# A re-ordered front, half of S from the adjacency's bytes, and contiguous wide operands in a graph-attention kernel

**Profile.** The page is one execution under the profiler, slowest core; times in us unless marked ns, Lnnn a source line. Parts: engine busy times, 40 slices in busy tenths (PEclk is TensorE's granted clock), DMA queues, the critical chain, the costliest instruction groups (busy, mean ns, idle before and its releaser), DMA issues.

```text
span 754.9 us, 23645 instructions
## 1 busy us (share of the span) xinstructions
PE 729.7 (97%) x10788; PEld 534.2 (71%) x10788; DVE 529.4 (70%) x754; ACT 460.0 (61%) x370; POOL 198.3 (26%) x199
## 2 busy tenths in 40 slices
PE   9998898999999999999999989999999999999997
PEld 4433798999999999999899987444444444444443
DVE  2563979799999999999999982899652233343434
ACT  0498799999999999999989911555331111000000
POOL 3357113444233434233452200333200000111011
PEclk9999999999999999999999999999999999999999
DMA  8796666655566565566555431222000000011111
GB/s 310 312 374 242 80 81 79 69 63 73 66 82 69 76 67 70 72 83 69 68 69 69 23 80 30 56 57 70 15 1 0 1 1 0 15 43 42 43 43 42
DMA packets 29394, 58.55 MB, mean 78 GB/s; under 512 B 3376, under 2 KB 11824, under 8 KB 27248
## 3 DMA queue, kind: packets, MB, share of 16 engines
q0 software_dynamic: 9216, 8.39, 20.7%
q1 hardware_dynamic: 18288, 45.39, 17.8%
q10 hardware_dynamic: 1792, 3.28, 1.3%
HBM read 77.89 MB, written 4.33 MB: 109 GB/s over the span
## 4 chain that ended last, share of the span: by engine, by line
PE 81%; ACT 8%; DVE 6%; DMA 2%; issue 2%; ACTq 0%; SPq 0%; POOL 0%; POOLq 0%; DVEq 0%
PE pb L1153 29%; PE pb L1096 20%; PE pb L1070 13%; PE pb L1102 4%; PE pb L1104 4%; ACT big L421 3%; PE pb L973 3%; ACT adjT L411 3%; PE pb L1123 2%; PE pb L1079 2%; PE pb L1099 2%; DMA big<-in_adj_turned 1%; DVE seq L872 1%; DVE rows L843 1%; DMA rows<-a_rows 1%
## 5 line engine op out<-in xcount | busy, mean ns | idle before, releaser
L421 ACT ACTIVATE big<-rows,room 128x2048 int8<-128x2048 f32 x179 | 340.6, 1992 | 4.5 <-DMA rows<-a_rows 4.3
L1096 PE MATMUL pb<-room,big 128*128 128x132 f16 x2712 | 182.0, 222 | 0.5 <-issue 0.5
L1096 PEld LDWEIGHTS pb<-room,big 128*128 128x128 fp8e4 x2712 | 165.5, 97 | 0.7 <-issue 0.7
L617 DVE TENSOR_TENSOR big<-big,adjT 128x512 uint32<-128x512 uint32 (+1 forms) x199 | 151.7, 808 | 5.8 <-ACT big L421 5.7
L1070 PE MATMUL pb<-room,adjT 128*128 128x66 f16 x3616 | 117.2, 194 | 4.8 <-issue 4.7
L1070 PEld LDWEIGHTS pb<-room,adjT 128*128 128x128 fp8e4 x3616 | 114.7, 97 | 5.4 <-issue 5.4
L1153 PE MATMUL pb<-big,S 128*128 128x512 f16 x512 | 110.7, 379 | 0.0
L1153 PE MATMUL pb<-big,adjT 128*128 128x512 f16 x496 | 107.2, 379 | 0.0
L612 DVE TENSOR_SCALAR big<-rows,negb 128x2048 uint8<-128x2048 f32 x77 | 98.6, 1292 | 0.2 <-DMA rows<-a_rows 0.2
L1153 PEld LDWEIGHTS pb<-big,S 128*128 128x128 fp8e4 x512 | 50.1, 98 | 60.7 <-issue 0.6
L1153 PEld LDWEIGHTS pb<-big,adjT 128*128 128x128 fp8e4 x496 | 48.5, 98 | 58.5
(11 more groups left out here) (131 smaller groups left out, 793.6 us busy)
## 6 DMA issues: line engine op xcount, KB each, us to landing
big<-in_adj_turned SPq DMA_DIRECT2D x16, 1024.0 KB, 7.9
rows<-a_rows SPq DMA_DIRECT2D x60, 256.0 KB, 4.0
S<-in_adj_turned POOLq DMA_DIRECT2D x32, 128.0 KB, 5.1
S<-in_adj POOLq DMA_DIRECT2D x32, 128.0 KB, 5.0
room<-in_x SPq DMA_DIRECT2D x16, 256.0 KB, 2.6
out<-room SPq DMA_DIRECT2D x15, 256.0 KB, 2.0
seq<-in_x_turned SPq DMA_DIRECT2D x2, 1024.0 KB, 13.5
rows<-in_L_gnn_W_seq SPq DMA_DIRECT2D x4, 256.0 KB, 4.8
```

What stands on the lines that cost most here:

```text
L421: act.activation(masks[:, slot, t, :].bitcast(i8), rows[:, 1 - slot, :], ACT.Relu, bias=steepb[:, t, bass.ds(h, 1)], scale=STEEP).then_inc ...
L617: dve.tensor_tensor(m, m, adjT[:, t0:t1, :].bitcast(u32), ALU.bitwise_and).then_inc(masked, t1 - t0)
L1096: last = pe.matmul(bank[:, at:at + GC], mask.bitcast(fp8), by_kind(k, jb), start=False, stop=stop, skip_group_check=True)
```

**Timings so far.**

| what | value |
|---|---|
| measured time, median of 3 | 752.35 us (751.18 to 753.89) |
| the profiled execution's own time | 756.75 us |
| its span | 754.9 us |
| TensorE busy | 729.7 us (97%) |
| VectorE busy | 529.4 us (70%) |
| ScalarE busy | 460.0 us (61%) |
| GpSimd busy | 198.3 us (26%) |
| granted TensorE clock | 0.997 |

**Computes.**

```python
# layer 0: attention, H = 16 heads of DH = 32
seq = (x @ W_seq).reshape(N, H, DH)
scores = score1[:, :, None] + score2[:, None, :]          # einsum of seq with a1, a2
scores = leaky_relu(scores, 0.2) + (1.0 - adj)[None] * -65500.0
hidden = einsum('hij,jhd->ihd', softmax(scores, -1), seq).reshape(N, D_IN)
h = elu(hidden @ W_out + b_out)
x = layernorm(x + h)
# layer 1: Coefficient2 = adj, A = adj
a = (adj + adj.T) * 0.5 + eye
dinv = a.sum(1) ** -0.5
y = adj @ (dinv[:, None] * a * dinv[None, :]) @ x
x = layernorm(x + y)
```

**Modification.**

- Wide operands: the values lie in memory as (part, kind, column). The mask products now read them in that order, 132 or 66 columns in one run, and the sums in PSUM take this order. Before, they were read by kind first, in four runs of 33, or written in two runs. The slope products read two runs, as before, and now also write two runs.
- S: VectorE makes the adj^T half of S8 from adjT's bytes by a shift and an "and" on 16-bit words; GpSimd's zeroing of S8 and 32 of the 64 accumulating transfers are gone (two instead of four per head).
- Front: VectorE makes all 16 compares of head 0 (before: 13, ScalarE 3). Of head 1, ScalarE makes 14 compares instead of 15. ScalarE converts blocks 0 to 3 of the adjacency ahead of its first other work. TensorE adds the last rows before projections 14 and 15. Values of blocks 8 to 15 are made by VectorE in two parts (before: 12 to 15 in one), and the slopes of head 0 start with the first 12 blocks for two groups.

```diff
-FRONT_PIECES = 8
-PER_HEAD = 4
-NACT0 = 3
-NACT1 = 15
+FRONT_PIECES = 4
+PER_HEAD = 2
+NACT1 = 14
-QCUTS = [0, 4, 8, 12]
+QCUTS = [0, 4, 8]
+VCUTS = [8, 12, 16]
...
 # GpSimd
-            pool.memset(S8[:, :, :].rearrange("p b n -> p (b n)").bitcast(fp32), 0.0).then_inc(s_zero, 1)
...
             def piece(n):
-                side, b, c = (near_v, adj_v)[n // (2 * NB)], n // 2 % NB, n % 2
+                b, c = n // 2, n % 2
                 at = slice(c * (N // 2), (c + 1) * (N // 2))
+                pool.wait_ge(s_half, b + 1)
                 if n:
                     pool.wait_ge(s_both, 16 * n)
-                pool.dma_start(S8[:, b, at], side[b][:, at], accum_op=ALU.add).then_inc(s_both, 16)
+                pool.dma_start(S8[:, b, at], adj_v[b][:, at], accum_op=ALU.add).then_inc(s_both, 16)
...
 # ScalarE
-            near(0)
-            near(1)
+            for b in range(4):
+                near(b)
...
             near(15)
-            act.wait_ge(rows_in[0], 16 * RQ)
-            compare(1, 0, 0)
-            seq_out(14)
             act.wait_ge(sums_mm, 4)
             act.activation(sums16, pb[SUM_BANK][:, :], ACT.Copy).then_inc(sums_ok, 1)
...
+            seq_out(14)
             seq_out(15)
-            for t in range(1, NACT0):
-                compare(1, t, 0)
...
 # VectorE
+            def half_sums(b0, b1):
+                for b in range(b0, b1):
+                    dve.wait_ge(near_ok, b + 1)
+                    dve.tensor_scalar(S8[:, b, :].bitcast(u16), adjT[:, b, :].bitcast(u16), 3, 0x0101,
+                                      ALU.logical_shift_right, ALU.bitwise_and).then_inc(s_half, 1)
...
+            half_sums(0, 4)
...
-            whole_rows(0, NDVE0)
+            whole_rows(0, NB)
+            half_sums(4, 12)
+            last_values(0)
+            half_sums(12, NB)
+            dve.wait_ge(s_half, NB)
             filled(0)
-            last_values()
-            for c in range(1, NG):
-                filled(c)
+            filled(1)
+            last_values(1)
+            filled(2)
+            filled(3)
...
 # TensorE
             add_rows(8, 12)
-            project(14, 0, KB)
-            project(15, 0, 2)
             add_rows(12, NB)
+            project(14, 0, 2)
             pe.wait_ge(sums_ok, 1)
             pe.wait_ge(seq_ok, FIRST)
             for c in range(4):
                 pe.matmul(pb[S_BANK + c][:, :], pick[:, c, :], sums16, start=True, stop=True).then_inc(fill_mm, 1)
-            project(15, 2, KB)
+            project(14, 2, KB)
+            project(15, 0, KB)
...
+            def sums_of(k, ib, kind):
+                return bass.AP(psum, (NG * k + ib // IPB) * CH + (ib % IPB) * IW + kind * C, [[8 * CH, P], [VC, 2], [1, C]])
...
+                        pe.matmul(sums_of(k, ib, 0), adjT[:, jb, ib * P:(ib + 1) * P].bitcast(fp8), one_kind(k, jb, 0),
+                                  start=False, stop=False, skip_group_check=True)
...
                             if i < WIDE and jb >= own:
-                                last = pe.matmul(bank[:, at:at + GC], mask.bitcast(fp8), by_kind(k, jb),
+                                last = pe.matmul(bank[:, at:at + GC], mask.bitcast(fp8), vals[:, k, jb, 0:GC],
                                                  start=False, stop=stop, skip_group_check=True)
...
                             elif jb >= own:
-                                pe.matmul(narrow, mask.bitcast(fp8), by_kind(k, jb)[:, :, 0, :],
+                                pe.matmul(bank[:, at:at + VC], mask.bitcast(fp8), vals[:, k, jb, 0:VC],
                                           start=False, stop=False, skip_group_check=True)
-                                last = pe.matmul(narrow, mask.bitcast(fp8w), by_kind(k, jb)[:, :, 1, :],
+                                last = pe.matmul(bank[:, at:at + VC], mask.bitcast(fp8w), vals[:, k, jb, VC:GC],
                                                  start=False, stop=stop, skip_group_check=True)
```

More of the change, by code:

```diff
@@ L19 @@
 COMP = 2
-FRONT_PIECES = 8
-PER_HEAD = 4
-NACT0 = 3
-NDVE0 = NB - NACT0
-NACT1 = 15
-NDVE1 = NB - NACT1
+FRONT_PIECES = 4
+PER_HEAD = 2
+NACT1 = 14
 LOW = 2.0 ** 11
@@ L37 @@
 i8 = mybir.dt.int8
+u16 = mybir.dt.uint16
 u32 = mybir.dt.uint32
@@ L51 @@
 WARM = 7
-SEQ_BANK = [0, 1, 3, 4, 5, 6, 2] + [b % 2 for b in range(FIRST, NB)]
+SEQ_BANK = [0, 1, 3, 4, 5, 6, 2] + [b % 2 for b in range(FIRST, NB - 1)] + [2]
 SUM_BANK, S_BANK, AB_BANK = 2, 3, 7
@@ L176, in build @@
         near_full = sem("near_full")
-        s_zero = sem("s_zero")
+        s_half = sem("s_half")
         s_code = sem("s_code")
@@ L201, in build @@
         high_ok = sem("high_ok")
+        first_vals = sem("first_vals")
         vals_ok = sem("vals_ok")
@@ L357, in _ @@
             pool.wait_ge(built, 8 * Q)
-            pool.sem_inc(vals_ok, 1)
-            pool.wait_ge(s_zero, 1)
+            pool.sem_inc(first_vals, 1)
             def piece(n):
-                side, b, c = (near_v, adj_v)[n // (2 * NB)], n // 2 % NB, n % 2
+                b, c = n // 2, n % 2
                 at = slice(c * (N // 2), (c + 1) * (N // 2))
+                pool.wait_ge(s_half, b + 1)
                 if n:
                     pool.wait_ge(s_both, 16 * n)
-                pool.dma_start(S8[:, b, at], side[b][:, at], accum_op=ALU.add).then_inc(s_both, 16)
+                pool.dma_start(S8[:, b, at], adj_v[b][:, at], accum_op=ALU.add).then_inc(s_both, 16)
             def weighted(h):
@@ L426, in late @@
                 act.wait_ge(joined_ok, heads)
-                act.activation(by_bank(Rl[:, :, :]), sums(k, C), ACT.Copy, scale=1.0 / VLOW).then_inc(low_ok, 1)
+                act.activation(by_bank(Rl[:, :, :]), sums(k, VC), ACT.Copy, scale=1.0 / VLOW).then_inc(low_ok, 1)
             def last_late(k, g):
                 act.wait_ge(group_done, H * NG + g + 1)
-                act.activation(Rl[:, IPB * g:IPB * (g + 1), :], sums(k, C)[:, g, :, :], ACT.Copy, scale=1.0 / VLOW)\
+                act.activation(Rl[:, IPB * g:IPB * (g + 1), :], sums(k, VC)[:, g, :, :], ACT.Copy, scale=1.0 / VLOW)\
                    .then_inc(low_ok, 1)
@@ L444, in _ @@
                 act.dma_start(a_dram[:, c * CH:(c + 1) * CH], abrow[2 * H * c:2 * H * c + H, :]).then_inc(arow_out, 16)
-            near(2)
             for b in range(2, 7):
@@ L451, in _ @@
                 act.dma_start(rows[:, 0, at], a_dram[0:1, at].broadcast_to((P, N // RQ))).then_inc(rows_in[0], 16)
-            near(3)
             near(4)
+            near(5)
             seq_out(7)
@@ L458, in _ @@
             act.activation(up[:, :, :], Wt[:, :, 0, 0:H], ACT.Exp, scale=ALPHA - 1.0).then_inc(e_ok, 1)
-            near(5)
             near(6)
+            near(7)
             seq_out(8)
-            near(7)
+            near(8)
             seq_out(9)
-            near(8)
             near(9)
+            near(10)
             seq_out(10)
-            near(10)
+            near(11)
             seq_out(11)
-            near(11)
             near(12)
+            near(13)
             seq_out(12)
-            near(13)
             near(14)
@@ L620, in whole_rows @@
                 for t in range(t0, t1):
-                    own_compare(1, NACT0 + t, 0)
+                    own_compare(1, t, 0)
+            def half_sums(b0, b1):
[3 more added lines that the diff above has]
+                                      ALU.logical_shift_right, ALU.bitwise_and).then_inc(s_half, 1)
             def filled(c):
@@ L636, in first_cut, with last_values @@
                 dve.tensor_tensor(m, m, adjT[:, :, at].bitcast(u32), ALU.bitwise_and).then_inc(first_masked, 1)
[L638 to L646, removed]
+            def last_values(n):
+                b0, b1 = VCUTS[n], VCUTS[n + 1]
+                dve.wait_ge(seq_ok, b1)
+                dve.memset(seq[:, b0:b1, :, DH:C], 1.0).then_inc(last_ones, 1)
+                dve.wait_ge(last_ones, n + 1)
+                w, hi = Wt[:, b0:b1, :, :], vals[:, 0, b0:b1, 0:VC]
+                dve.tensor_tensor(w, seq[:, b0:b1, 0:1, :].broadcast_to((P, b1 - b0, 2, C)),
+                                  vv[:, :, b0:b1, 0:1].rearrange("p k b o -> p b k o").broadcast_to((P, b1 - b0, 2, C)),
                                   ALU.mult).then_inc(weighted_ok, 1)
-                dve.wait_ge(weighted_ok, 1)
+                dve.wait_ge(weighted_ok, n + 1)
                 dve.tensor_scalar(hi, w.rearrange("p b k c -> p b (k c)"), 1.0 / VLOW, None, ALU.mult).then_inc(high_ok, 1)
-                dve.wait_ge(high_ok, 1)
-                dve.scalar_tensor_tensor(vals[:, 0, b0:, VC:GC], hi, -VLOW, w.rearrange("p b k c -> p b (k c)"),
+                dve.wait_ge(high_ok, n + 1)
+                dve.scalar_tensor_tensor(vals[:, 0, b0:b1, VC:GC], hi, -VLOW, w.rearrange("p b k c -> p b (k c)"),
                                          ALU.mult, ALU.add).then_inc(vals_ok, 1)
@@ L661, in _ @@
             dve.wait_ge(rows_in[0], 16 * RQ)
-            whole_rows(0, NDVE0)
```

(88 more changed lines are left out.)

**After the run.** New time over old: 0.9934, so faster.

| | median | runs | ratio to the kernel before, 95% interval |
|---|---|---|---|
| before | 752.37 us | 20 | |
| after | 747.54 us (744.10 to 754.27) | 20 | 0.9934 (0.9912 to 0.9956) |
| before, beside it again | 755.87 us | 12 | |
| after, again | 747.75 us (745.45 to 753.93) | 8 | 0.9898 (0.9863 to 0.9933) |

The change made the kernel faster by 4.8 us in the first comparison and by 8.1 us in the second. The kernel after took the same time in both; the kernel before did not. The profiled executions are single ones: 756.75 us before (4.4 us above its median) and 748.43 us after, spans 754.9 and 746.6 us. So their difference of 8.3 us shows where time goes, but it is larger than the first pair of medians.

A forecast was written before the change was run, and what follows sets the result against it. The prediction took the front's chain to the second row load and head 1's compares, then TensorE's 22.93 us a head, as bounds; 4.5 + 6 + 2 = 12.5 us, taken as 11 with ScalarE close behind: 741 us, 734 to 749.5.

The forecast's parts named there:

- the front (4.5 us): Front up to head 1's compares: row load about 2.5 us sooner plus one compare fewer, 1.9 us; together about 4.5 us.
- the layout (6 us): Steady heads, TensorE's pace: cheaper mask products, perhaps 0.4 us a head arriving beside ScalarE; 6 us over 14 heads.
- the transfers (2 us): Halved accumulating transfers free GpSimd, on which VectorE waited 17.0 us, mostly slack; perhaps 2 us come back.
- the 3 ns forecast: Wide mask products in the heads: about 60.5 ns for 132 columns should fall to about 57.5 ns.
- the rival: Four-run read costs nothing, slopes' scattered writes cost 1.4 ns on 3,616, VectorE's front work delays masks; about 756 us; slower 0.08.
- The row load about 2.5 us sooner: Front: compares leave ScalarE's chain, row sums and fill precede projections 14 and 15, four blocks convert early; second load 2.5 us sooner.
- One compare fewer is 1.9 us: Front, ScalarE's compares for head 1: one of 15 fewer saves 28.51/15 = 1.9 us.
- VectorE's additions are off the path: VectorE's three compares, sixteen byte operations and extra values go mostly into the page's fourth slice, where it is 3 tenths busy.

**Why the prediction held its direction and missed its size.**

The prediction was 741 us with a range of 734 to 749.5, a gain of 11.4 us. Measured were 747.54 us and a gain of 4.8 us (752.37 to 747.54), 8.1 us in a second comparison. Direction and range held; the size was more than twice the first measurement. That the range held is partly luck: the front (4.5 us) and the layout (6 us) were put too high, the transfers (2 us) too low, and the errors cancelled in part.

The main cause of the gain is the halving of GpSimd's accumulating transfers. With that part alone on the kernel before, the time fell from 755.58 to 748.19 us, ratio 0.9890 (0.9846 to 0.9934), while the whole change measured 0.9934 and 0.9898. Most of it comes from the attention heads, as the eight profiled executions show: with 64 transfers beside the heads, 13 heads lost 4.7 to 5.2 us to gaps of TensorE; with 32 they lost 0.0 to 0.5 us, whatever the layout and the front were. The rest lies ahead of the heads and is seen in single executions only.

What TensorE stops for can be read from the traces: blocks of its own instructions that come late. The stop below (kernel before, timeline of TensorE) lies in the middle of a run of slope products; the second view is the line of the instruction queue between 368.6 and 369.6 us.

```profile
369.11 1.03 PE L1070 MATMUL pb<-room,adjT 128*128 128x66 f16 x28
371.13 1.03 PE L1070 MATMUL pb<-room,adjT 128*128 128x66 f16 x28 [0.99 <-issue]
```

```profile
q8 instruction: 1, 0.02, 5.6%
```

The page has 84 such packets of 16 KB, 1.38 MB, in either kernel, about one for every 128 of the 10,788 products. In the three profiled executions with 64 transfers TensorE stops 17 times in the 13 heads without anything that the profile names. All 17 stops lie where one block of about 128 products ends, several at the same product in two kernels, and each ends 1.3 to 1.6 us after the next packet has landed (here at 369.55 us). With 64 transfers a packet begins to move 1.1 to 1.3 us after TensorE began the block before it (medians of the heads), with 32 transfers 0.2 to 0.7 us. The Trainium skill, page "Runtime: NRT & Kernel Launch", section "Instruction fetch mechanics", says that an engine's instructions come by DMA in 16 KiB blocks through a queue of their own, and that crossing a block is mostly hidden. The trace agrees: with 32 transfers one stop of this kind is left in the 13 heads of five executions, beside the one that all eight have in head 15. Why the packets begin later stays open; a DMA share of 0.58 instead of 0.35 fits, and no run isolates it.

- **"Perhaps 2 us come back" from the transfers: mis-sized, and for the wrong reason.** I read VectorE's 17.0 us of waiting for GpSimd's product as the cost and called most of it slack. The part alone was worth 7.4 us. VectorE's wait did go to 0.0, but TensorE's lost time did not hang on it: nearly all of TensorE's waits in the heads are "issue", waits for nothing that the profile shows. The rows that should have priced the term were the uneven head lengths. One head took 22.93 us, as I quoted, but the mean over 13 heads was 303.5/13 = 23.3 us. I took a head without stops (an undisturbed one) for the pace, so 5 us of gaps were in no term of my sum.
- **"0.4 us a head arrives, 6 us over 14 heads" from the layout: mis-sized.** The layout alone changed an undisturbed head from 22.94 to 22.77 us, 2.4 us over 14 heads, and the kernel by 0.9956 (0.9926 to 0.9987), 2.1 us by medians. That the old order, read in four runs of 33 columns, costs time was right in kind: 14 wide products fell from 0.85 to 0.82 us, about 2 ns each, against the 3 ns forecast. What the sum left out I had put into the rival alone: the slopes now write two runs in PSUM. With the slopes written in one run again a head took 22.59 us, so this write costs 22.77 - 22.59 = 0.18 us a head, half of what the mask products gained (22.94 - 22.59 = 0.35). Over the head's 256 products of this kind that is 0.18/256 = 0.7 ns each, half of the 1.4 ns that the rival put it at without a row. The Trainium skill, page "PSUM — Partial Sum Buffer", section "Specifications (TRN2)", says that any non-contiguous access pattern slows matmuls significantly. The trace agrees in direction; in size it is 0.7 of about 31 ns for two runs of 33 columns.
- **"The row load about 2.5 us sooner": wrong.** It is released when the last projection ends. That was at about 77 us before, and at 78.0 to 82.6 us in the four profiled executions with the new front (blocks 0 to 3 converted early, the last row sums ahead of projections 14 and 15), against 75.4 to 77.2 us in the four with the old one. ScalarE converts four blocks early, but then stands idle 4.24 us in its queue until the score rows have gone through DRAM, so the last block is ready 2.6 us earlier and no more (68.8 instead of 71.4 us in the profiled pair). TensorE, which is asked for the last row sums before projections 14 and 15, waits for that block 2.50 us (up to 4.02 in the others) and has 16 projection records left behind it instead of 4. I counted the wait that was removed and not the work that was moved behind another wait. The clock made it worse: in the three executions that waited 3.33 to 4.02 us, TensorE then ran stretches of 4 to 6 us at a mean granted clock of 0.50 to 0.58, so mostly at the lower of its two levels (1.2 instead of 2.4 GHz), and the row load came at 80.9 to 82.6 us; behind the wait of 2.50 us it kept 1.00, and the load came at 78.0.
- **"One compare fewer is 1.9 us": right.** Head 1's compares took 26.61 instead of 28.51 us. With the later start this leaves 0.7 us. The rest of the 2.3 us by which head 2 started earlier in the profiled pair was no part of the plan: VectorE's last cut for head 1 took 0.69 us instead of 2.26 (below).
- **VectorE's additions are off the path: right.** The sixteen byte operations took 6.7 us in all, mostly in time in which VectorE had stood idle before, and the first fill started only 0.7 us after its input was ready (73.5 and 72.9 us).

What the front is worth in the whole stays open. Alone it measured 0.9965 (0.9932 to 0.9998), 1.2 us by medians. Taken out of the whole change, it left 748.11 us beside 747.75, no difference that these runs can show. Nothing here speaks for the 4.5 us of the forecast, though the interval alone does not exclude it. In the six executions without it the mean granted clock ran from 0.989 to 0.996 and the time from 749.89 down to 744.36 us, so time and clock moved together over 5.5 us, more than the difference looked for. The three parts (layout 0.44%, transfers 1.10%, front 0.35%, each alone) add up to 1.89%, more than the 0.66% and 1.02% measured for the whole. They share one set of runs of the kernel before, 3.2 us above its first median, and a sum of three counts that difference three times. Moving a conversion ahead of ScalarE's wait for the score rows was not tried.

**What to carry to other kernels.**

Price a steady stage by its mean period over many rounds, not by one clean round: the difference (here 23.3 against 22.94 us) is a term of its own, and a background stream of transfers can be what it hangs on, without any engine's wait naming it. Waits for nothing visible that return every so many instructions are worth holding against the packets of the instruction queue. When work is moved ahead of a wait, follow what is then left behind that wait. When an operand's order in memory is changed, price the write side of every product that shares the accumulator: here it took back half of the gain.

**What was not expected of the hardware.**

A VectorE cut of two operands took 2.26 us in the kernel before, beside a product of GpSimd's, and 0.69 us in the kernel after, where that product started later (timelines; first the kernel before, VectorE and GpSimd, then the kernel after):

```profile
114.38 2.26 DVE L617 TENSOR_TENSOR big<-big,adjT 128x512 uint32<-128x512 uint32 x1 [1.20 <-ACT big L421]
...
113.73 2.35 POOL L373 TENSOR_TENSOR Wt<-seq,vv 128x1056 f32<-128x1056 f32 x1
```

```profile
113.67 0.69 DVE L610 TENSOR_TENSOR big<-big,adjT 128x512 uint32<-128x512 uint32 x1 [1.20 <-ACT big L420]
...
117.52 2.02 POOL L372 TENSOR_TENSOR Wt<-seq,vv 128x1056 f32<-128x1056 f32 x1 [4.93 <-DVE room L725]
```

The cut ended at 116.64 us, just after GpSimd's product (116.08). The Trainium skill, page "SBUF — State Buffer", section "Who interferes with whom", says that a VectorE instruction with two SBUF inputs contends with a GpSimd instruction that reads SBUF and that the loser blocks for the whole instruction; the trace agrees with that. GpSimd's products themselves went from 4502 to 2093 ns in the mean; why is not shown.

After a wait of 3.33 us in the front, TensorE was granted a lower clock: the whole change's second profiled execution, stretch by engine, then granted clock, DMA share and GB/s:

```profile
66.00:72.00 6.00, 2.67 (x34) 0.67 (x32) 5.99 (x11) 5.08 (x8) 5.56 (x6) 1.00 0.26 109
72.00:76.00 4.00, 4.00 (x10) 1.53 (x7) 2.70 (x8) 0.60 (x1) 1.81 (x3) 0.58 0.17 4
```

Busy 2.67 of 6 us in one stretch, it ran the next at a mean of 0.58, so mostly at 1.2 instead of 2.4 GHz; four projection records took 3.55 us there, and 1.98 us in the first execution, where it had waited 2.50 us and kept its clock. The two other executions with the new front did the same: after waits of 3.75 and 4.02 us their clock over 72 to 76 us was 0.50 and 0.79. A wait ahead of the projections can thus cost more than its own length.
